# Causal attention units from the longest to the shortest, with z copied ahead of the exponentials

## What was changed

The causal units go from chunk 3 down to chunk 0, all four groups at each chunk, in the order 0, 1, 2, 3 for odd chunks and 3, 1, 2, 0 for even ones. The plan then walks through the units: when a unit's group is in none of the three buffers, it is loaded into the buffer whose group is used again last. This makes seven k loads for each causal attention where there were ten, and a load brings only the keys that are still needed (4, 4, 4, 4, 3, 2 and 1 chunks). A load is issued after the scores of the unit that last used the buffer, now ahead of the load of q. On ScalarE the copy of the previous unit's z comes before both exponentials of step 2, where it came between them. The order of the first attention is as before.

```diff
--- before.py
+++ after.py
@@ -425,17 +425,21 @@
     def __init__(self, causal):
         self.causal = causal
         if causal:
-            rising = [(0, c) for c in range(NC)]
-            falling = [(g if c % 2 else NG - g, c) for c in reversed(range(NC)) for g in range(1, NG)]
-            self.units = rising + falling
+            self.units = [(g, c) for c in reversed(range(NC)) for g in ((0, 1, 2, 3) if c % 2 else (3, 1, 2, 0))]
         else:
             self.units = [(g, c) for g in range(NG) for c in range(NC)]
         self.k_loads = []
-        self.k_load_of = []
-        for g, c in self.units:
-            if not self.k_loads or self.k_loads[-1] != g:
-                self.k_loads.append(g)
-            self.k_load_of.append(len(self.k_loads) - 1)
+        self.k_of = []
+        held = [None] * NK
+        for u, (g, c) in enumerate(self.units):
+            if g not in held:
+                ahead = [h for h, _ in self.units[u:]]
+                b = max(range(NK), key=lambda b: (held[b] is None, ahead.index(held[b]) if held[b] in ahead else len(ahead), -b))
+                last_use = max((v for v in range(u) if self.units[v][0] == held[b]), default=None)
+                held[b] = g
+                self.k_loads.append((g, b, c + 1 if causal else NC, last_use))
+            b = held.index(g)
+            self.k_of.append((b, sum(load[1] == b for load in self.k_loads)))
         self.blocks = [4 * (c + 1) if causal else NT for g, c in self.units]
         self.steps = [(u, kb) for u in range(len(self.units)) for kb in range(self.blocks[u])]
         self.first_step = [sum(self.blocks[:u]) for u in range(len(self.units) + 1)]
@@ -532,12 +536,13 @@
                     sp.dma_start(q_rows[u % NQ][row:row + 2, :, :].rearrange("n p s -> n (p s)"), zeros[:, :]).then_inc(zeros_in[u % NQ], 16)
 
             def load_k(n):
-                g, b = plan.k_loads[n], n % NK
+                g, b, chunks, _ = plan.k_loads[n]
+                s = chunks * BANK
                 for i in range(2):
                     for a in range(2):
                         rows = slice(64 * i + 16 * a, 64 * i + 16 * a + 16)
-                        sp.dma_start(k_rows[b][rows, :, :].rearrange("r p s -> r (p s)"),
-                                     k_dram.rearrange("(g i d) n p s -> g i (d n) (p s)", g=NG, i=2)[g, i]).then_inc(k_in[b], 16)
+                        sp.dma_start(k_rows[b][rows, :, 0:s],
+                                     k_dram.rearrange("(g i d) n p s -> g i (d n) p s", g=NG, i=2)[g, i, :, :, 0:s]).then_inc(k_in[b], 16)
 
             def load_q(u):
                 g, c = units[u]
@@ -577,15 +582,14 @@
                     put_max(u + 1)
                 if u > 0:
                     store_z(u - 1)
-                n = plan.k_load_of[u]
-                more_k = (u + 1 == NU or plan.k_load_of[u + 1] != n) and n + NK < len(plan.k_loads)
-                if u + NQ < NU or more_k:
+                freed = [n for n, load in enumerate(plan.k_loads) if load[3] == u]
+                if u + NQ < NU or freed:
                     sp.wait_ge(st_full, 2 * plan.first_step[u + 1])
+                for n in freed:
+                    load_k(n)
                 if u + NQ < NU:
                     zero_max(u + NQ)
                     load_q(u + NQ)
-                if more_k:
-                    load_k(n + NK)
             store_z(NU - 1)
             for b in range(2):
                 sp.wait_ge(z_out[b], ZOUT * (NU // 2))
@@ -695,11 +699,11 @@
                 at = plan.from_column(u, kb)
                 if s >= NPROBS:
                     act.wait_ge(pv_done, s - NPROBS + 1)
+                if u > 0 and kb == 2:
+                    take_z(u - 1)
                 for pr in range(2):
                     act.wait_ge(st_full, 2 * s + pr + 1)
                     nc.scalar.activation(probs[s % NPROBS][:, pr, :, at:BANK], st[pr][:, :, at:BANK], ACT.Exp, scale=scale).then_inc(st_free, 1)
-                    if pr == 0 and u > 0 and kb == 2:
-                        take_z(u - 1)
             take_z(NU - 1)
 
 
@@ -713,7 +717,7 @@
                     if tile:
                         qt, pr, kc, i = tile
                         g, c = units[u]
-                        b = plan.k_load_of[u] % NK
+                        b, nth = plan.k_of[u]
                         if e == plan.begun_at[u]:
                             pe.wait_ge(q_in[u % NQ], QIN * (u // NQ + 1))
                             if u == 0:
@@ -722,7 +726,7 @@
                                 pe.wait_ge(more_clear, MORE)
                             if u >= NQ:
                                 pe.wait_ge(zeros_in[u % NQ], 32 * (u // NQ))
-                            pe.wait_ge(k_in[b], KIN * (plan.k_load_of[u] // NK + 1))
+                            pe.wait_ge(k_in[b], KIN * nth)
                         if e >= NRING:
                             pe.wait_ge(ring_free, e - NRING + 1)
                         w = plan.width(qt, c, kc)
@@ -739,7 +743,7 @@
 
             def scores(s, pr):
                 u, kb = steps[s]
-                b = plan.k_load_of[u] % NK
+                b = plan.k_of[u][0]
                 at = plan.from_column(u, kb)
                 if s > 0:
                     pe.wait_ge(st_free, 2 * (s - 1) + pr + 1)
```

## What the kernel has to compute

```python
# layer 0, first attention: softmax over all keys, then only keys at or after the query count
qk = einsum('bhqd,bhkd->bhqk', q, k) / sqrt(s)
p = softmax(qk, axis=-1) * triu(ones((s, s)))
z = einsum('bhqk,bhkd->bhqd', p, v)

# layer 0, second attention (rotary) and layer 1, first attention: causal
scores = einsum('bhqd,bhkd->bhqk', q, k) * scale      # q k / sqrt(d) in layer 1
scores = where(tril(ones((s, s))), scores, lowest)
z = einsum('bhqk,bhkd->bhqd', softmax(scores, axis=-1), v)
```

## Baseline

| | us |
|---|---|
| median of 3 runs | 2693.38 |
| profiled execution, own time | 2694.99 |
| its span | 2693.1 |
| TensorE busy | 2297.7 (85%) |
| VectorE busy | 1897.4 (70%) |
| ScalarE busy | 1412.1 (52%) |
| GpSimd busy | 352.5 (13%) |
| mean granted TensorE clock | 0.895 of full |

### Profiler output for the unedited kernel

How to read it: one execution, slowest core, us unless ns; L and a number is a source line. 1 busy time by engine, 2 the same in 40 slices (tenths; PEclk the granted TensorE clock), 3 DMA queues, 4 the chain that set the end, 5 groups by cost and what they waited for, 6 DMA issues and landing times. The chain is left out here.

```text
span 2693.1 us, 40170 instructions
## 1 busy us (share of the span) xinstructions
PE 2297.7 (85%) x14544; PEld 1027.6 (38%) x14544; DVE 1897.4 (70%) x3935; ACT 1412.1 (52%) x2105; POOL 352.5 (13%) x559
## 2 busy tenths in 40 slices
PE   4799999999997469999985997699999968979896
PEld 2333333333332133333333443333333333644473
DVE  4788898889882568888853554688888458437644
ACT  1066677677775105667761222147677623853582
POOL 2000000000000010000120000100001214313430
PEclk8599999999999658999986998589999778989898
DMA  4310100000000150111230001501212224613460
GB/s 174 59 25 7 27 7 11 7 12 7 8 2 4 51 110 7 28 34 29 36 47 2 1 0 60 102 7 27 38 29 33 47 72 153 194 54 117 161 192 16
DMA packets 78397, 134.42 MB, mean 50 GB/s; under 512 B 16784, under 2 KB 39056, under 8 KB 76176
## 3 DMA queue, kind: packets, MB, share of 16 engines
q1 hardware_dynamic: 74912, 121.82, 18.3%
q10 hardware_dynamic: 3312, 10.33, 1.3%
HBM read 58.90 MB, written 13.63 MB: 27 GB/s over the span
## 5 line engine op out<-in xcount | busy, mean ns | idle before, releaser
L700 ACT ACTIVATE att_probs<-psum 128x1024 f32<-128x1024 f32 (+3 forms) x1152 | 1037.9, 951 | 619.5 <-PE psum L748 617.7
L658 DVE TENSOR_REDUCE att_part_max<-psum 128x1 f32<-128x512 f32 x1792 | 1127.5, 683 | 161.8 <-PE psum L730 158.1
L730 PE MATMUL psum<-k_rows,att_q_rows 64*128 64x512 f32 (+3 forms) x2304 | 819.4, 484 | 100.5 <-DMA att_q_rows<-q_pieces 52.9
L730 PEld LDWEIGHTS psum<-k_rows,att_q_rows 64*128 64x128 f32 x2304 | 360.8, 197 | 757.4 <-DVE att_part_max L658 534.6
L773 PE MATMUL psum<-att_probs,v_aug 128*9 128x512 f32 (+3 forms) x3712 | 446.3, 555 | 19.2 <-ACT att_z_sb L692 19.0
L748 PE MATMUL psum<-att_q_rows,k_rows 64*128 64x512 f32 (+3 forms) x2304 | 421.4, 408 | 13.5 <-ACT att_probs L700 9.2
L655 DVE CUSTOM_DVE_ANT_0 att_masked<-psum,mask_max_sb 128x384 bf16<-128x384 f32 (+3 forms) x512 | 232.8, 486 | 82.2 <-PE psum L730 77.4
L748 PEld LDWEIGHTS psum<-att_q_rows,k_rows 64*128 64x128 f32 x2304 | 240.1, 194 | 90.1 <-ACT att_probs L700 57.8
L608 POOL TENSOR_SCALAR_AFFINE_SELECT att_probs<-att_probs 128x256 f32<-128x256 f32 x256 | 102.5, 406 | 814.3 <-ACT att_probs L700 812.0
L769 PE MATMUL psum<-att_probs,att_one_only 128*9 128x512 f32 (+3 forms) x1280 | 147.8, 534 | 10.2 <-ACT att_z_sb L692 10.0
L614 POOL TENSOR_SCALAR_AFFINE_SELECT att_diag<-att_probs 128x256 f32<-128x256 f32 x128 | 50.3, 407 | 718.4 <-ACT att_probs L700 631.6
(11 more groups left out here) (249 smaller groups left out, 1985.2 us busy)
## 6 DMA issues: line engine op xcount, KB each, us to landing
k_rows<-k_pieces SPq DMA_DIRECT2D x96, 256.0 KB, 8.1
lproj_swapped<-lproj_other SPq DMA_DIRECT2D x128, 128.0 KB, 2.1
latt_k<-local_k_T SPq DMA_DIRECT2D x32, 384.0 KB, 3.0
att_q_rows<-q_pieces SPq DMA_DIRECT2D x168, 64.0 KB
lproj_table<-in_tables SPq DMA_DIRECT2D x16, 512.0 KB, 4.3
latt_q<-local_q_T SPq DMA_DIRECT2D x32, 256.0 KB, 2.4
latt_v_seen<-local_v_tok SPq DMA_DIRECT2D x64, 128.0 KB, 2.4
latt_v_seen<-local_v_tok SPq DMA_DIRECT2D x32, 256.0 KB, 2.4
```

What stands on the lines that cost most here:

```text
L658: nc.vector.tensor_reduce(column, ring[e % NRING][:, 0:w], AX.X, ALU.max).then_inc(ring_free, 1)
L700: nc.scalar.activation(probs[s % NPROBS][:, pr, :, at:BANK], st[pr][:, :, at:BANK], ACT.Exp, scale=scale).then_inc(st_free, 1)
L730: nc.tensor.matmul(ring[e % NRING][:, 0:w], q_rows[u % NQ][rows, pr, qt * P:(qt + 1) * P].bitcast(F32R), k_rows[b][rows, pr, kc * BANK:kc ...
```

## On the chip

Faster: a run takes 1.5% less time than it did.

The changed kernel took 2650.56 us, the median of 4 runs from 2648.89 to 2656.92, against 2691.36 us for the kernel before beside it (4 runs, 2685.63 to 2704.46): a ratio of 0.9846, 95% interval 0.9806 to 0.9886. The profiled execution took 2648.89 us, its span 2647.1 us.

A forecast was written before the change was run, and what follows sets the result against it. The prediction took TensorE to set slot length in the causal attentions, with VectorE busy throughout the maxima phase ahead of the first scores. Its terms: 2693 + 3 (order and loads) - 20 (copy of z) = about 2676 us, range 2654 to 2696.

The forecast's parts named there:

- the term for z: TensorE's waits for the copy of z over 48 units: starting it about one exponential earlier saves 20 of 29 us.
- The step on the order of the units: Causal attentions: three equal slots for three rising ones save 29 us, a longer first maxima phase costs 29 us, cancelling.
- The way to the other side: First long slot of each causal attention runs at half clock, some 20 us more, ending near 2715 us; no own chance.
- The step on the k loads: Causal attentions: the dropped k loads were not waited for; the last one left may cost TensorE 1 to 2 us.

## Afterwards

### Why the prediction was wrong

The main cause is the place of the copy of z, ScalarE's copy of a finished unit's products out of their bank, for which TensorE waits before the next unit's products. Put ahead of the exponentials alone, with order and loads as before, it takes the kernel from 2694.67 to 2652.22 us, a ratio of 0.9847; the whole change has 0.9846. The new order and loads without it give 5 us (0.9980), and on top of it nothing that the times show.

The step that failed is the size of the term for z. The prediction said that of 29 us in which TensorE waited for the copy "most of that wait should go, some of it coming back as later exponentials", and counted 20 us; alone it gave 42 us, of which the traces show 10.3 us in the first attention and 31.7 us in the two causal ones. Two things were missed, the first by far the larger.

First, almost nothing came back. With the copy early the first attention got 10.3 us shorter, where its matmuls had waited 10.0 us. In the third attention seven slots, stretches from one store of maxima to the next, ran at full clock in both kernels; they went from 226.18 to 220.38 us, 0.83 us for each border between units. That is a little more than the 0.65 us (9.8 us over 15 borders) that the waiting matmuls show and less than the 0.98 us (14.7 us) of the waiting weight loads. The prediction started from the matmul rows alone; the same view of the kernel before also has these rows of weight loads, 43.5 us in all:

```profile
  PEld psum L773: 28.7, 30
...
  PEld psum L769: 14.8, 15
```

The 10.3 us of the first attention and thirty causal borders at 0.83 us make 35 of the 42 us. What came back as later exponentials is small: the matmuls of scores waited 12.6 us for them with the copy early, 9.2 us before. ScalarE had the time: the copy of one unit runs in 0.63 us while TensorE is busy with scores and maxima.

Second, the granted clock changed with it, which leaves 7 us net. In the kernel before, slots toward the end of each causal attention fell from 1.00 to between 0.92 and 0.53, and the last five stretches of the third attention took 78.65 us; with the copy early they took 66.50 us at 1.00 throughout, and in the second attention 67.37 instead of 76.64 us. That is 21.4 us, of which five borders at 0.83 us in each explain 8.3 us; the other 13 us go with the clock. About half of these were lost again earlier, above all in one slot of the third attention that ran at 0.77 and took 44.16 us with the copy early, against 39.01 us at 1.00 before. Taken the other way, the copy behind both exponentials made the kernel 65 us slower while its matmuls waited only 38.4 us longer; the granted clock over the whole program was 0.879 to 0.881 in its four runs, 0.888 to 0.902 in those of the kernel before and 0.895 to 0.905 with the copy early. So longer waits go with a lower clock in these runs; that the clock explains all of what the waits leave over is inferred, not shown. The Trainium skill (TensorE: Matmul & The Clock Gate, "What's actually happening") says that the engine's clock is held at half by default and that activity releases it; the trace agrees in so far as the last five stretches of the third attention, with the same order and loads and without the matmuls' waits, kept the full clock, but the slot at 0.77 had no wait for the copy either.

Why the copy was late at all can be read from ScalarE's rows at one border of the kernel before: it started at 2071.81 us, when the first exponential of its step ended, though nothing it needed came from that exponential; TensorE's products followed at 2072.45 us, 0.05 us after the copy's end. The Trainium skill (TensorE: Matmul & The Clock Gate, "Architectural detail: the array is 16× 32×32, not 1× 128×128") calls the queues of ScalarE and VectorE strictly first in, first out; the trace agrees.

The step on the order of the units held. The maxima phase ahead of the first scores was forecast to grow by 29 us, and three rising slots (the first units of the old order, each longer than the one before) against three slots as long as their neighbours to give 29 us back. From the first k load to the first store of maxima the third attention takes 57.19 us after the change and 27.01 us before, 30.2 us more; the three extra slots after the change, of three, two and one chunk, take 30.47 + 18.81 + 13.47 = 62.75 us against 94.35 us for the rising ones, 31.6 us less. Net, order and loads without the early copy gave 1.5 and 1.9 us in the two causal attentions, where 0 to 2 us more had been forecast for each. The way to the other side, a first long slot that stays at half clock and takes some 20 us more, did not come about: the clock rises within that slot, which took 42.62 us against 40.26 us for the next.

The step on the k loads held as to which loads matter: six fewer in each causal attention, with order and copy as before, changed nothing (ratio 1.0002). The wait for the last one was forecast at 1 to 2 us and was longer: with the whole change TensorE waited 5.4 us for it in the second attention and 3.8 us in the third, and that slot took 14.46 and 13.47 us where the old order with the early copy took 12.31 and 12.30 us. In the third attention the clock fell to 0.50 in the next slot, which took 12.75 us instead of 9.20. These two slots cost 4.7 us there; the whole third attention takes 455.41 us in the new order and 452.37 us in the old one, both with the early copy, and the second 450.02 and 449.46 us.

### What to carry to other kernels

A small copy that frees a bank is worth trying ahead of every long operation on its engine that it doesn't need, close to the point where its own input is ready: here the place in ScalarE's order, not the work, cost 42 us. In this kernel the waits of the engine that bounds a stretch counted in full, and for somewhat more than their matmul rows; so read the weight-load rows too, and the granted clock of the stretch beside the wait. Leaving out loads that nobody waited for gave no gain here, and a load issued one short slot ahead of its use became a wait of 4 to 5 us.

### What had not been expected

In the kernel before, the two last stretches of the third attention ran at a granted clock of 0.53 and 0.58, with single waits of TensorE below one microsecond; with the copy early they ran at 1.00. Which wait brings the clock down is not settled by these runs. With fewer loads the dips moved to other slots, the whole change ended its third attention at 0.50 and 0.71 although its copy was early too, and one trace of each kernel was read. At the start of the first attention the clock stays at 0.50 although the matmul rows are almost without gaps, 41.62 us busy of 42.00. VectorE is busy for 41.92 us of that phase, so a full clock would probably have given little there; no run tests it.
